# Moving the routing's way-back arithmetic into the second expert, and re-spacing the chunk preparation inside attention

## The chip, the cores and the metric

One Trainium2 chip; the program uses one of its cores. The metric is the device time of one execution in microseconds (us). The profile of one execution gives, beside the span from the first to the last instruction, what each engine did: PE is TensorE (PEld its weight loads), DVE is VectorE, ACT is ScalarE, POOL is GpSimd and SP is SyncE, which here issues DMAs only.

## What is computed

Two blocks over x of shape (2, 1024, 256), each adding a token mixer and a feed-forward part to the residual:

```python
x = x + attention(conditioned_linear(x, cond_8))           # 2 heads of 128, causal, rotary on half of each head
x = x + moe_top2(glu_expert_per_batch_row(x, cond_8))      # 8 experts, top 2, capacity 640 tokens each
x = x + min_gru(gemma_moe(x, cond_8))                      # two chosen MLPs and a shared one per batch row
x = x + ternary_ffn(lora_linear(x, cond_8))
...
cap = int(N * K * CF / E)                                  # 640
top_v, top_i = jax.lax.top_k(x @ Wg.T, K)
gates = jax.nn.softmax(top_v, axis=-1)
exp_batches = zeros.at[flat_e, pos_safe].set(x[tok], mode='drop')
h = jnp.einsum('ecd,edf->ecf', exp_batches, W1)
inp, gate = jnp.split(h, 2, axis=-1)
exp_out = jnp.einsum('eci,eid->ecd', jax.nn.gelu(inp, approximate=False) * gate, W2)
gathered = exp_out[flat_e, jnp.minimum(pos_safe, cap - 1)]
out = jax.ops.segment_sum(jnp.where(keep, gates_f, 0.0)[:, None] * gathered, tok, num_segments=N)
```

## The kernel before, in words

**An order written out by hand.** `plan()` writes one list of units for each engine (`pe`, `act`, `dve`, `pool`, `sp`). `tensor_program`, `scalar_program`, `vector_program`, `pool_program` and `sync_program` walk these lists and put semaphore waits in front of each unit, so each engine works strictly in the order of its list. `weave(main, side)` advances the generator `side` by one step after each step of `main`; a bare `yield` in a side generator moves everything behind it one main step later. Most products are made of three matmuls (high x high, low x high, high x low), since each fp32 operand is split into a rounded part (`*_hi`, made by ACT) and the rest (`*_lo`, made by DVE or POOL).

**Attention.** The 2048 tokens are four chunks of 512 (`NCH`); chunks 0 and 1 are the first batch row. `attention(c)` runs 8 tiles (2 heads, 4 query tiles of 128). For a tile PE computes the scores `S`, DVE their row maximum (`max`, line 1514), ACT the exponential (`exp`, line 1220), DVE the reciprocal of the sum, POOL the normalization (`norm`, line 1838), PE the transposes `T` (line 974), ACT copies them out (`p_col`), and PE multiplies with the values for each pair of tiles (`PV`, line 983). `T` of a tile comes two tiles after its `S`. Between the tiles of one chunk the side generator prepares the next chunk: `rotated("k", c)` and `rotated("q", c)` compute two products (`same`, `kept`), ACT copies the part that is to be rotated (`same_in`, line 1193), SP swaps its halves by four DMAs (`swap`, line 1944), DVE multiplies with cosines (`cosines`, line 1497) and, when the swap has landed, the swapped half with sines (`sines`, line 1500), and DVE and POOL add half of the partitions each (`rope_1`, line 1509, and `rope_0`, line 1832). `value_tiles(c)` makes the values (`v`, then `v_row` on ACT, line 1208). `folded(1)` makes the folded weights of the second batch row (`fold`, `fold_hi`, `fold_lo`), and `later_input(2)` splits chunk 2 of x (`x0_hi` on ACT, line 1168, `x0_lo` on DVE, line 1482). `same`, `kept`, `v`, `fold`, `PV` and the output projection share a ring of two PSUM banks, so each waits until the one two places before has been read out.

**Routing and experts.** After the first expert layer the tokens are routed chunk by chunk. The last product, `inv`, gives the token of each slot; ACT copies it to integers (`slots`, line 1299), POOL gathers the rows of each expert by an indirect DMA (`gather`, line 1883), which also waits until SP's stores of all x rows (line 1956) have landed. PE transposes the gathered rows (`xe`, line 1051), ACT and DVE split them (`xe_hi`, line 1305, `xe_lo`, line 1663). While PE has nothing to do it runs idle matmuls (`spin`, line 924), counted by `SPIN`.

An expert has 8 up steps (2 halves of 320 tokens, 4 tiles of the hidden width) and 5 down steps. An up step is 12 matmuls on PE into two banks of a ring of four (`w1`), `gelu0` on ACT (line 1309), the product with the other half `prod1` on DVE (line 1670), `he_hi` on ACT (line 1315) and `he_lo` on DVE (line 1675). The first `w1` of step i+2 needs the bank that `gelu0` of step i has read, the second the one that `prod1` has read. A down step is `w2` into a ring of two banks, read by `yrow` on DVE (line 1682) and stored by SP. `coming_expert(e + 1)` is the side of expert e: six `wf_hi` on ACT (line 1296) and `wf_lo` on POOL, one behind each of the up steps 0 to 5, and five `xe` behind steps 6 to 10.

**The way back.** The results of the experts are fetched for each token by row numbers and multiplied with gates. `gap`, `gate_exp` (ACT exponential, line 1318), `back_rows`, `back_kept` and `back_gates` compute these; they are needed only when all experts are done. `pick1_sub`, `pick1_exp` (ACT exponential, line 1321), `pick1_norm` and `pick1_a` to `pick1_e` choose the two MLPs of the next layer. All of them are chains of tiny DVE operations (16 to 32 columns, each waits for the one before). In the kernel before, `gap` to `back_gates` stand between `slots` and the first gathered rows, and the six `pick1` groups from `pick1_norm` on behind `yrow` 0, 2 and 4 of experts 1 and 2.

Of the kernel before, what the change touches and what calls it, by code (L numbers as in the profile page):

```python
# [69 lines left out]
def weave(main, side, every=1):  # L70
    for n, _ in enumerate(main, 1):
        if n % every == 0:
            next(side, None)
        yield
    yield from side


def some(steps, n):
    for _ in range(n):
        if next(steps, "ended") == "ended":  # L80
            return
        yield


def chain(*steps):
    for s in steps:
        yield from s


def run(steps):  # L90
    for _ in steps:
        pass
# [5 lines left out]

SPIN = {"first scores": 12, "logits": 5, "slots": 8, "first rows": 27, "first tile": 30, "next tile": 7, "token MLP": 4}


def plan():

    pe, act, dve, pool, sp = [], [], [], [], []
# [13 lines left out]
    def spin(n, at):  # L120
        unit = ("spin", len(banks), n)
        banks[unit] = (at,)
        pe.append(unit)

    def product(ring, *unit):
        bank(unit, ring)
        pe.append(unit)
# [4 lines left out]
    def share_banks(long):  # L132
        use("score", [(0, 1), (2, 3)] if long else [(0,), (1,), (2,), (3,)])
        use("out", [(6,), (7,)])
# [6 lines left out]
    def split_input(c):  # L141
        act.append(("x0_hi", c))
        dve.append(("x0_lo", c))

    def folded(b):
        for a in range(2):
            for m in range(KD):
                product("out", "fold", b, m, a)
                act.append(("fold_hi", b, m, a))
                dve.append(("fold_lo", b, m, a))  # L150
                yield

    def later_input(c):
        split_input(c)
        yield
# [16 lines left out]
    def rotated(w, c):  # L172
        product("out", "same", w, c)
        act.append(("same_in", w, c))
        sp.append(("swap", w, c))
        yield
        product("out", "kept", w, c)
        act.append(("skip", w, c))
        dve.append(("cosines", w, c))
        yield  # L180
        if c == 1:
            yield
        dve.append(("sines", w, c))
        dve.append(("rope_1", w, c))
        pool.append(("rope_0", w, c))
        yield

    def value_tiles(c):
        for t in range(0, QT, 2):
            product("out", "v", c, t)  # L190
            act.append(("v_row", c, t))
            yield
# [6 lines left out]
    def advance(new=None):  # L199
        pairs, chunks = turned[:], project[:]  # L200
        old = normed.pop(0) if len(normed) > (1 if new else 0) else None
        if old:
            for g in groups(old[0], old[2]):
                product("turn", "T", *old, g)
                act.append(("p_col", *old, g))
        if new:
            product("score", "S", *new)
            dve.append(("max", *new))
        if old and old[2] % 2:
            turned.append(old)  # L210
        if new:
            act.append(("exp", *new))
        if scored:
            u = scored.pop(0)
            dve.append(("recip", *u))
            pool.append(("norm", *u))
            normed.append(u)
        if new:
            scored.append(new)
        yield  # L220
        for u in pairs:
            turned.pop(0)
            product("out", "PV", *u)
            act.append(("o_hi", *u))
            dve.append(("o_lo", *u))
            if u[1] == NH - 1 and u[2] == QT - 1:
                project.append(u[0])
            yield
        for c in chunks:
            project.pop(0)  # L230
            product("out", "out", c, 0)
            dve.append(("resid", c, 0))
            product("out", "out", c, 1)
            dve.append(("resid", c, 1))
            act.append(("x1_hi", c))
            dve.append(("x1_lo", c))
            yield

    def attention(c):
        for h in range(NH):  # L240
            for i in range(QT):
                yield from advance((c, h, i))
# [31 lines left out]
    pool.append(("wo_lo",))  # L274
    spin(SPIN["first scores"], 4)
    share_banks(False)
    run(weave(attention(0), chain(rotated("k", 1), rotated("q", 1), value_tiles(1))))
    pool.append(("ld_pack0", 0))
    share_banks(True)
    fold = folded(1)  # L280
    run(weave(attention(1), chain(some(fold, 2), later_input(2), fold, rotated("k", 2), later_input(3), rotated("q", 2), value_tiles(2))))
    share_banks(False)
    run(weave(attention(2), chain(rotated("k", 3), rotated("q", 3), value_tiles(3))))
    share_banks(True)
# [27 lines left out]
    def logits(c):  # L312
        spin(SPIN["logits"], 6)
        product("turn2", "lgT", c)
        act.append(("lg_row", c))
        routing.append(route_chunk(c))
        yield

    def route_chunk(c):
# [30 lines left out]
        if last:  # L350
            spin(SPIN["slots"], 6)
        if c == 0:
# [38 lines left out]
    while routing:  # L391
        routing = [g for g in routing if next(g, "ended") != "ended"]
    act.append(("slots",))
    dve.append(("gap",))
    dve.append(("pick1_sub",))
    act.append(("gate_exp",))
    act.append(("pick1_exp",))
    for s in ("back_rows", "back_kept", "back_gates"):
        dve.append((s,))


    use("work", [(0,), (1,), (2,), (3,)])
    use("turn3", [(4,), (5,)])
    use("down3", [(6,), (7,)])

    picks = ["pick1_norm", "pick1_a", "pick1_b", "pick1_c", "pick1_d", "pick1_e"]

    def turn_in(e, first=0, end=ST):
        for j in range(first, end):
            product("turn3", "xe", e, j)  # L410
            act.append(("xe_hi", e, j))
            dve.append(("xe_lo", e, j))
            yield

    def coming_expert(e):
        if e == 1:
            yield from turn_in(0, FIRST_HALF, ST)
        yield from split_expert(e)
        if e + 1 == G:
            pool.append(("ld_mlp", 0))  # L420
        yield
        yield from turn_in(e)
# [12 lines left out]
    def down_expert(e):  # L435
        for j in range(ST):
            product("down3", "w2", e, j)
            dve.append(("yrow", e, j))
            if e and j % 2 == 0 and picks:
                dve.append((picks.pop(0),))  # L440
            yield

    def split_mlp(n):
# [12 lines left out]
    gather(0)  # L456
    spin(SPIN["first rows"], 6)
    run(turn_in(0, 0, FIRST_HALF))
    for e in range(G):
        expert = chain(up_expert(e), down_expert(e))  # L460
        if e + 1 < G:
            gather(e + 1)
            run(weave(expert, coming_expert(e + 1)))
        else:
            run(weave(expert, split_mlp(0)))


    def combine_tile(tt):
# [4 lines left out]
        if tt < QT:  # L473
            spin(SPIN["next tile"] if tt else SPIN["first tile"], 4)
        product("work", "yt", tt)
# [37 lines left out]
    run(combine_tiles(0, QT))  # L513
    spin(SPIN["token MLP"], 4)
    pool.append(("ld_mlp", 1))
# [1545 lines left out]
```

## Time and profile before

| | |
|---|---|
| time, median of 3 runs | 1012.08 us (1011.15 to 1014.09) |
| profiled execution, its own time | 1014.09 us |
| its span, first to last instruction | 1012.8 us |
| mean granted TensorE clock | 0.992 |
| PE busy | 959.8 us (95%) |
| DVE busy | 496.9 us (49%) |
| ACT busy | 436.5 us (43%) |
| POOL busy | 273.0 us (27%) |

The profiled execution is the slowest of the three runs; about 1.3 us of its time lie outside its span. The engine with the most busy time is PE, so what counts in any stretch is whether PE stands still there and for whom. All times in what follows are us from the start of the span.

### The profile page before, as it was taken

Reading aid. Unit: us, or ns where it says so; the run is one execution under the profiler, and the core shown is the slowest. Engines: PE = TensorE matmul, PEld = TensorE weight load, DVE = VectorE, ACT = ScalarE, POOL = GpSimd, SP = SyncE. Lnnn points to the kernel's source line nnn. Section 1 sums busy time; section 2 is a strip of 40 time slices with the busy share of each in tenths; the row PEclk is TensorE's granted clock in tenths of the full one; section 3 lists DMA queues with packets and bytes.
Section 4 is the critical chain, followed back from the end, with each engine's and each line's share of the span. In section 5 each row is a group of like instructions: output and inputs, shape, how many; then the busy total and the mean of one; then the engine's idle time right before and its main releaser. Section 6 shows DMA issues by size and latency. Waiting matters only on the chain.

```text
span 1012.8 us, 13230 instructions
## 1 busy us (share of the span) xinstructions
PE 959.8 (95%) x4938; PEld 787.5 (78%) x4938; DVE 496.9 (49%) x947; ACT 436.5 (43%) x819; POOL 273.0 (27%) x243
## 2 busy tenths in 40 slices
PE   5989999999889999989799999999999999998998
PEld 4667767777689999987487788888888888886786
DVE  5745453466545554444367533333333333688544
ACT  2555564413154444544234334244343342326675
POOL 1333221402156555536543004123041140100000
PEclk9999999899999999999899999999999999999999
DMA  7130001102224534440521300302003003000011
GB/s 260 43 104 21 22 2 62 74 22 84 101 56 124 137 118 128 120 151 32 192 53 42 125 1 0 125 1 84 41 1 125 0 1 125 1 1 0 2 41 42
DMA packets 21647, 67.48 MB, mean 67 GB/s; under 512 B 4496, under 2 KB 11920, under 8 KB 19280
## 3 DMA queue, kind: packets, MB, share of 16 engines
q1 hardware_dynamic: 16304, 38.83, 10.8%
q0 software_dynamic: 4704, 26.49, 9.0%
q10 hardware_dynamic: 576, 1.31, 0.4%
q8 instruction: 40, 0.66, 0.3%
q14 instruction: 23, 0.19, 0.1%
HBM read 55.09 MB, written 9.44 MB: 64 GB/s over the span
## 4 chain that ended last, share of the span: by engine, by line
PE 70%; DVE 13%; ACT 7%; issue 6%; DMA 3%; SPq 1%; another core or an unknown queue 0%; POOL 0%; DVEq 0%; ACTq 0%; POOLq 0%
PE banks L909 15%; PE banks L911 14%; PE banks L910 14%; PE banks L1098 4%; PE banks L1099 4%; PE banks L1097 4%; PE banks L983 3%; PE banks L967 2%; PE banks L1147 1%; PE banks L1146 1%; PE banks L1133 1%; PE banks L1134 1%; DVE hidden L1670 1%; PE banks L974 1%; ACT mlp_hi L1334 1%
## 5 line engine op out<-in xcount | busy, mean ns | idle before, releaser
L909 PE MATMUL banks<-input_hi,mlp_hi 128*128 128x512 f32 x384 | 154.2, 402 | 3.7 <-DVE input_lo L1706 3.7
L911 PE MATMUL banks<-input_hi,mlp_lo 128*128 128x512 f32 x384 | 153.3, 399 | 0.0
L910 PE MATMUL banks<-input_lo,mlp_hi 128*128 128x512 f32 x384 | 153.0, 398 | 0.0
L1902 POOL TENSOR_TENSOR mlp_lo<-weight_stage,mlp_hi 128x768 fp32r<-128x768 f32 x40 | 73.6, 1841 | 242.2 <-ACT mlp_hi L1334 242.2
L1349 ACT CAST hidden_hi<-hidden 128x512 fp32r<-128x512 f32 x96 | 59.8, 623 | 177.6 <-DVE hidden L1716 109.0
L1722 DVE TENSOR_TENSOR hidden_lo<-hidden,hidden_hi 128x512 fp32r<-128x512 f32 x96 | 66.5, 693 | 71.7 <-ACT hidden_hi L1349 71.7
L1716 DVE SCALAR_TENSOR_TENSOR hidden<-banks,L_expert_weight,gelu 128x512 f32<-128x512 f32 x64 | 48.1, 751 | 101.6 <-PE banks L911 101.3
L1872 POOL TENSOR_TENSOR ffn_w_lo<-weight_stage,ffn_w_hi 128x512 fp32r<-128x512 f32 x48 | 62.1, 1296 | 112.2 <-ACT ffn_w_hi L1296 112.2
L909 PEld LDWEIGHTS banks<-input_hi,mlp_hi 128*128 128x128 f32 x384 | 72.7, 189 | 20.8 <-DVE residual L1701 4.1
L911 PEld LDWEIGHTS banks<-input_hi,mlp_lo 128*128 128x128 f32 x384 | 72.8, 190 | 17.2
L909 PE MATMUL banks<-expert_in_hi,ffn_w_hi 128*128 128x320 f32 x256 | 82.0, 320 | 4.2 <-DVE hidden L1670 2.2
L910 PEld LDWEIGHTS banks<-input_lo,mlp_hi 128*128 128x128 f32 x384 | 73.1, 190 | 16.6
L1343 ACT ACTIVATE gelu<-banks 128x512 f32<-128x512 f32 x96 | 57.6, 600 | 65.2 <-PE banks L911 65.1
L910 PE MATMUL banks<-expert_in_lo,ffn_w_hi 128*128 128x320 f32 x256 | 79.7, 311 | 0.0
L911 PE MATMUL banks<-expert_in_hi,ffn_w_lo 128*128 128x320 f32 x256 | 79.6, 311 | 0.0
L1098 PE MATMUL banks<-hidden_lo,mlp_hi 128*128 128x512 f32 x192 | 75.3, 392 | 0.0
L1097 PE MATMUL banks<-hidden_hi,mlp_hi 128*128 128x512 f32 x192 | 75.1, 391 | 0.0
L1099 PE MATMUL banks<-hidden_hi,mlp_lo 128*128 128x512 f32 x192 | 75.1, 391 | 0.0
L909 PEld LDWEIGHTS banks<-expert_in_hi,ffn_w_hi 128*128 128x128 f32 x256 | 48.6, 190 | 7.3 <-ACT gelu L1309 3.6
L909 PE MATMUL banks<-ffn_w_hi,expert_hidden_hi 128*128 128x256 f32 x160 | 48.0, 300 | 3.8 <-DVE y_rows L1682 3.5
L1675 DVE TENSOR_TENSOR expert_hidden_lo<-hidden,expert_hidden_hi 128x320 fp32r<-128x320 f32 x64 | 33.9, 530 | 34.1 <-ACT expert_hidden_hi L1315 34.1
L1315 ACT CAST expert_hidden_hi<-hidden 128x320 fp32r<-128x320 f32 x64 | 29.5, 461 | 48.3 <-DVE hidden L1670 46.7
(295 smaller groups left out, 2113.0 us busy)
## 6 DMA issues: line engine op xcount, KB each, us to landing
weight_stage<-in_packF SPq DMA_DIRECT2D x8, 1536.0 KB, 7.3
weight_stage<-in_shared SPq DMA_DIRECT2D x2, 3072.0 KB, 10.7
expert_output<-y_rows SPq DMA_DIRECT2D x40, 128.0 KB
weight_stage<-in_cond_w SPq DMA_DIRECT2D x4, 512.0 KB, 9.7
residual<-in_xT SPq DMA_DIRECT2D x4, 512.0 KB, 11.2
first_half_swapped<-first_half SPq DMA_DIRECT2D x32, 64.0 KB, 2.0
routed_input<-x_rows SPq DMA_DIRECT2D x16, 128.0 KB, 1.7
weight_stage<-in_ffn_w SPq DMA_DIRECT2D x2, 1024.0 KB, 8.3
```

The lines of the kernel that those rows point to most:

```text
L909: pe.matmul(o, wh, dh, start=(i == 0), stop=False)
L910: pe.matmul(o, wh, dl, start=False, stop=False)
L911: last = pe.matmul(o, wl, dh, start=False, stop=(i == len(terms) - 1))
L1097: pe.matmul(o, dh[:, i, ms], hiD[r][:, :], start=first, stop=False)
L1098: pe.matmul(o, dh[:, i, ms], loD[r][:, :], start=False, stop=False)
L1099: last = pe.matmul(o, dl[:, i, ms], hiD[r][:, :], start=False, stop=final)
L1343: act.activation(gelu_t[n % 2][:, :], bank(("gu", *key, 0)), ACT.Gelu_apprx_tanh, bias=0.0).then_inc(done)
L1349: act.copy(hiD[n % 4][:, :], prod_t[n % 2][:, :]).then_inc(done)
L1716: dve.scalar_tensor_tensor(prod_t[m % 2][:, :], o, wsel[:, n // 3, n % 3:n % 3 + 1], gelu_t[m % 2][:, :], ALU.mult, ALU.mult).then_inc(done)
L1722: dve.tensor_tensor(loD[m % 4][:, :], prod_t[m % 2][:, :], f(hiD[m % 4][:, :]), ALU.subtract).then_inc(done)
L1872: pool.tensor_tensor(lo, src, f(hi), ALU.subtract).then_inc(done)
L1902: pool.tensor_tensor(wDl[s][:, qs], stage[:, qs], f(wDh[s][:, qs]), ALU.subtract).then_inc(done)
```

## The change

Five edits, all in `plan()`:

1. In `rotated`, the empty step for chunk 1 is gone: `sines`, `rope_1` and `rope_0` of `k` and `q` of chunk 1 stand one tile step earlier.
2. `later_input(2)` moves from `attention(1)`, where it stood between the second and third `fold`, to `attention(0)`, between `rotated("k", 1)` and `rotated("q", 1)`.
3. `gap`, `pick1_sub`, `gate_exp`, `pick1_exp` and the three `back_*` groups leave the place between `slots` and the first gathered rows.
4. They and the six `pick1` groups form `way_back()`, woven into expert 1, one step behind each of its up steps: step 0 takes `gap`, `gate_exp`, `pick1_sub`, `pick1_exp`, `pick1_norm` and `back_rows`, steps 1 and 2 `back_kept` and `back_gates`, steps 3 to 7 `pick1_a` to `pick1_e`. The down steps of experts 1 and 2 lose the `pick1` groups.
5. `SPIN["first rows"]` is 22 instead of 27.

```diff
-SPIN = {"first scores": 12, "logits": 5, "slots": 8, "first rows": 27, "first tile": 30, "next tile": 7, "token MLP": 4}
+SPIN = {"first scores": 12, "logits": 5, "slots": 8, "first rows": 22, "first tile": 30, "next tile": 7, "token MLP": 4}
...
         dve.append(("cosines", w, c))
         yield
-        if c == 1:
-            yield
         dve.append(("sines", w, c))
...
-    run(weave(attention(0), chain(rotated("k", 1), rotated("q", 1), value_tiles(1))))
+    run(weave(attention(0), chain(rotated("k", 1), later_input(2), rotated("q", 1), value_tiles(1))))
...
-    fold = folded(1)
-    run(weave(attention(1), chain(some(fold, 2), later_input(2), fold, rotated("k", 2), later_input(3), rotated("q", 2), value_tiles(2))))
+    run(weave(attention(1), chain(folded(1), rotated("k", 2), later_input(3), rotated("q", 2), value_tiles(2))))
...
     act.append(("slots",))
-    dve.append(("gap",))
-    dve.append(("pick1_sub",))
-    act.append(("gate_exp",))
-    act.append(("pick1_exp",))
-    for s in ("back_rows", "back_kept", "back_gates"):
-        dve.append((s,))
...
-    picks = ["pick1_norm", "pick1_a", "pick1_b", "pick1_c", "pick1_d", "pick1_e"]
+    def way_back():
+        dve.append(("gap",))
+        act.append(("gate_exp",))
+        yield from pick1()
+
+    def pick1():
+        dve.append(("pick1_sub",))
+        act.append(("pick1_exp",))
+        dve.append(("pick1_norm",))
+        dve.append(("back_rows",))
+        yield
+        dve.append(("back_kept",))
+        yield
+        dve.append(("back_gates",))
+        yield
+        for s in ("pick1_a", "pick1_b", "pick1_c", "pick1_d", "pick1_e"):
+            dve.append((s,))
+            yield
...
             dve.append(("yrow", e, j))
-            if e and j % 2 == 0 and picks:
-                dve.append((picks.pop(0),))
             yield
...
-            run(weave(expert, coming_expert(e + 1)))
+            run(weave(weave(expert, way_back()) if e == 1 else expert, coming_expert(e + 1)))
```

## Rows read from the trace of the kernel before

**Rows 1.** The page, busy time, share and instructions of each engine

```profile
PE 959.8 (95%) x4938; PEld 787.5 (78%) x4938; DVE 496.9 (49%) x947; ACT 436.5 (43%) x819; POOL 273.0 (27%) x243
```

**Rows 2.** The chain that ended last, in attention of chunk 0: start, length, what

```profile
41.89 2.05 DMA first_half_swapped<-first_half
...
44.06 0.70 DVE times_sin L1500
...
46.42 0.59 ACT first_half L1193
...
48.84 2.02 DMA first_half_swapped<-first_half
...
53.36 0.78 ACT weight_stage L1220 x2
...
54.67 0.38 PE banks L953
```

**Rows 3.** Timeline of chunk 2's input split, ACT and DVE: start, length, instruction

```profile
63.47 1.05 ACT L1168 CAST input_hi<-residual 128x1024 fp32r<-128x1024 f32 x1
64.55 1.23 DVE L1482 TENSOR_TENSOR input_lo<-residual,input_hi 128x1024 fp32r<-128x1024 f32 x1 [0.36 <-ACT input_hi L1168]
```

**Rows 4.** Waits of PE from 57 to 100: total us, times, longest

```profile
PE banks L909 <- DVE folded_lo L1487: 1.1, 1, 1.1
PE banks L909 <- DVE input_lo L1524: 0.8, 1, 0.8
```

**Rows 5.** Timeline from slots to first rows: start, length, idle before, what ended it

```profile
273.45 6.00 PE L924 MATMUL banks<-earlier_token,identity_bf 128*128 128x512 bf16 x27
273.85 1.28 ACT L1318 ACT_TABLE_LOAD   x1
275.14 0.22 ACT L1318 ACTIVATE raw_gates<-largest_difference 128x16 f32<-128x16 f32 x1
275.50 0.97 POOL L1883 DMA_INDIRECT gathered<-routed_input,token_of_slot  x1 [18.79 <-DMA routed_input<-x_rows]
280.32 0.75 PE L1051 MATMUL banks<-identity,gathered 128*128 128x128 f32 x4 [0.87 <-DMA gathered<-routed_input,token_of_slot]
282.71 1.28 ACT L1309 ACT_TABLE_LOAD   x1
```

**Rows 6.** First rows, by window: busy PE, PEld, DVE, ACT, POOL, granted clock, DMA, GB/s

```profile
282.00:284.00 2.00, 1.03 (x5) 0.83 (x5) 0.42 (x1) 1.66 (x2) 1.69 (x2) 0.74 0.75 82
284.00:286.00 2.00, 2.00 (x9) 2.00 (x8) 0.00 (x0) 0.44 (x1) 1.40 (x2) 0.50 0.55 156
286.00:288.00 2.00, 2.00 (x14) 1.99 (x14) 0.70 (x2) 0.70 (x2) 1.34 (x2) 0.91 0.42 121
```

**Rows 7.** Timeline of one up step of expert 1, ACT, DVE, PE

```profile
313.07 0.46 ACT L1315 CAST expert_hidden_hi<-hidden 128x320 fp32r<-128x320 f32 x1 [0.67 <-DVE hidden L1670]
...
313.96 0.43 ACT L1309 ACTIVATE gelu<-banks 128x320 f32<-128x320 f32 x1
...
316.40 0.49 DVE L1670 TENSOR_TENSOR hidden<-banks,gelu 128x320 f32<-128x320 f32 x1 [0.42 <-ACT gelu L1309]
318.33 0.49 DVE L1670 TENSOR_TENSOR hidden<-banks,gelu 128x320 f32<-128x320 f32 x1 [0.42 <-ACT gelu L1309]
...
314.44 0.41 PE L909 MATMUL banks<-expert_in_hi,ffn_w_hi 128*128 128x320 f32 x1
```

**Rows 8.** Waits in the up steps of expert 1, from 309 to 324

```profile
PEld banks L909 <- ACT gelu L1309: 1.1, 5, 0.4
```

**Rows 9.** Timeline, first and last of `pick1_e`'s 8 operations, on DVE

```profile
357.57 0.15 DVE L1650 TENSOR_TENSOR tiny<-tiny 128x2 f32<-128x2 f32 x1
...
358.95 0.16 DVE L1655 SCALAR_TENSOR_TENSOR L_expert_weight<-tiny 128x2 f32<-128x2 f32 x1
```

**Rows 10.** Timeline where expert 1 turns to its down steps, DVE and PE

```profile
327.64 0.42 DVE L1682 COPY y_rows<-banks 128x256 f32<-128x256 f32 x1
...
328.12 0.39 PE L909 MATMUL banks<-ffn_w_hi,expert_hidden_hi 128*128 128x256 f32 x1
```

## The prediction, made before the changed kernel was run

> **What bounds the kernel now.** I read the page first: PE is busy 95% of the span [rows 1], so only stretches in which PE stands still can be shortened, and anything that makes PE stand still lengthens the kernel. Then I took the three places that the change touches, each by its timeline.
>
> *Attention of chunk 0.* The chain of waits does not run over PE's matmuls here. It runs over the rotation of chunk 1: k's swap lands at 43.94, `sines` runs at 44.06, `max` and `exp` of the next tile follow, then `same_in` of q ends at 47.01, q's swap lands 3.85 us later at 50.86, and behind it come `sines`, `max`, `exp`, `v_row` and at last PE's `v` at 54.67, for which PE had waited 1.5 us [rows 2]. So every us that q's `same_in` is later, PE is later too. In attention of chunk 1 PE waits 1.9 us in two places: for the last `fold_lo`, and for an `o_lo` that stands behind a split of x [rows 4].
>
> *Slots to first rows.* POOL's first gather starts when the stores of the x rows have landed, and PE's first transpose waits 0.87 us for that gather's rows although 27 idle matmuls had filled the time up to 279.45 [rows 5]. The two exponentials and their table load on ACT lie in this hole.
>
> *Expert 1.* An up step needs 12 matmuls on PE; at the 14 in 2.00 us of the third window of [rows 6] that is 1.7 us, but the steps come every 1.93 us (the two products on DVE at 316.40 and 318.33) [rows 7]. That is the loop `prod1`, `he_hi`, `wf_hi`, `gelu0`, next `prod1`: ACT and DVE take turns, in order. PE waits for `gelu0` five times in this stretch, 1.1 us [rows 8]: w1 of step 3 starts at 314.44, right behind the end of `gelu0` of step 1 at 314.39 [rows 7]. PE has no lead over ACT and DVE, though both are busy less than half of the time [rows 1]. Idle DVE time in the loop is 0.42 us ahead of each product [rows 7].
>
> **The change part by part.**
>
> *Edit 1 and 2, attention of chunk 0: +3.5 us.* With the empty step gone, `sines` of k stands ahead of the fourth tile's `max` instead of behind it. The swap still lands at 43.94 [rows 2], so DVE stands for some 2.3 us before it, and that `max`, which had run meanwhile, the reciprocal behind it and so the third tile's `norm` are queued behind the wait. `sines` takes 0.70 [rows 2], `rope_1` on half of the partitions no less, and with hand-overs `max` runs from about 45.6; its exponential takes 0.78 [rows 2]. Then comes the moved split: `x0_hi` on ACT, about 0.95 us net here as a 1.05 us instruction, and `x0_lo` on DVE, 1.1 net of 1.23 [rows 3], since ACT's `exp` of the fifth tile waits for a `max` behind `x0_lo`. `same_in` of q stands behind all that: 0.72 + 0.78 + 0.95 + 1.14 with 0.1 of hand-overs, 3.7 us later than before. The swap takes its 3.85 us again; the tail after it is `max` and `exp` of the seventh tile instead of the eighth (0.2 us shorter). PE resumes about 3.5 us later. Bounds: at least 1.7, the delay of the x split alone, if the early `sines` costs nothing; at most 3.5 and a fall of the clock. On PE the hole shows first as a wait of some 2.7 us for the third tile's `T` (from 44.5), later as one for `same_in` of q. Where PE had stood and run by turns at the first rows, the granted clock read 0.74, 0.50 and 0.91 in three windows of 2 us [rows 6]; 0.50 is 1.2 instead of 2.4 GHz, so it was low for 1.04 + 2.0 + 0.36 = 3.4 us, and a busy PE loses half of that, 1.7 us. One such fall in attention makes the upper end 5.2.
>
> *Edit 2, attention of chunk 1: -1.4 us.* The split is gone from between the folds and the last `fold` comes earlier than k's `same`, with a tile's scores between them. The wait of 1.1 for `fold_lo` goes; of the 0.8 I give back less than half, since `x0` of chunk 3 still stands in the way. Bounds: 0 and -1.9 [rows 4].
>
> *Edit 3 and 5, slots to first rows: 0.* The work taken out lay behind x's last store on DVE and behind `slots` on ACT, beside the gather's 5 us of DMA that sets the start of the transposes [rows 5]. Five spins fewer end 1.1 us earlier; PE waits 2.0 us instead of 0.9 for the same rows. Cover gone, price nothing, but the clock, which already falls in this place [rows 6], may fall sooner, later, twice or not at all: the bounds are -1.7 and +1.7. The table load for gelu stays: `ACT_TABLE_LOAD` at 282.71 was ahead of `gelu0`'s data and hidden [rows 5].
>
> *Edit 4, expert 1, ACT: +3.0 us.* Behind `he_hi` of step 0 ACT now switches the table to the exponential and back: two loads of 1.28 us, two exponentials in 0.3 us (one takes 0.22), and 0.1 twice for overlaps lost [rows 5]. `wf_hi` and `gelu0` of step 1, and so PE's w1 of step 3, stand behind it. No work covers it, as PE starts w1 of step 3 the moment this `gelu0` ends [rows 7]. After it PE is ahead by two steps, held by its four banks; the loop still takes 1.93 us, so nothing is made good. The lower bound is 0.4, the exponentials alone, if exp needs no table of its own beside gelu; the upper one 5.6, if each switch holds ACT for twice its load.
>
> The Trainium skill (ScalarE: Activation LUTs, What ACT_TABLE_LOAD costs) adds a drain of about 1.38 us to each load of 1.283, some 2.66 per switch. By that rule the two switches would cost 5.3 us and the sum would be 2.8 higher. The rows of this case show the next activation 0.01 us behind the load.
>
> *Edit 4, expert 1, DVE: +2.8 in the loop and +1.5 behind it.* A chain of tiny operations runs at 0.19 us each (8 in 1.54 us [rows 9]). They stand between `he_lo` of a step and the next product, where 0.42 us are idle; the rest is added to the loop. Step 0's groups lie beside ACT's table loads: 0. `back_kept` (3 operations, 0.6): +0.2. `back_gates` (2): 0. `pick1_a` (5, 1.0): +0.6. `pick1_b` (4, 0.8): +0.4. `pick1_c` (6, 1.2): +0.8. `pick1_d` (4) shares its place with `xe_lo`, which has used up the idle time: +0.8. Sum 2.8. `pick1_e` (8) stands ahead of the next `xe_lo` and of `yrow` 0, and PE's third `w2` needs the bank that `yrow` 0 reads: before, it started at 328.12, `yrow` ended at 328.06 [rows 10]. So +1.5, whole. Bounds for both together: 1.5, if PE's two `w2` steps ahead cover the loop's part, and 6.2, if all 32 operations behind step 0 count in full.
>
> *Edit 4, what is taken out:* 6 groups behind `yrow` in experts 1 and 2, mostly under running `w2`; I credit 0.1 us, bounds 0 and -0.5.
>
> **Sum.** 3.5 - 1.4 + 0 + 3.0 + 2.8 + 1.5 - 0.1 = 9.3 us. The profiled execution took 1014.1 us (span 1012.8 and 1.3 around it), so it would take 1023.4. The median of the runs is 2.0 lower, 1012.1, so I predict 1021.4 us. From that place on PE is the bound and the delay is handed down. All lower ends: 1.7 - 1.9 - 1.7 + 0.4 + 1.5 - 0.5 = -0.5; all upper ends: 5.2 + 1.7 + 5.6 + 6.2 = 18.7. Neither is likely.
>
> **Rivals.**
>
> *PE's lead absorbs it (faster).* In both places the delay sits on ACT and DVE; if PE really runs ahead of them (its starts in the profile are exact, its ends are modelled), delays up to that lead cost nothing. It decides from a lead of 3.5 us in attention and 7.3 in expert 1. Left are the savings: 1.9 in attention of chunk 1 and 0.5 in experts 1 and 2, and 0.9 if a gather no longer shares time with ACT's exponentials: -3.3, 1008.8 us. For it: DVE 49%, ACT 43% busy [rows 1]. Against it: PE's five waits for `gelu0` [rows 8] and the chain over the swaps [rows 2].
>
> *Given back (within 0.3%).* The delay is there, but waits of PE further down end at times of their own, for instance a hole ahead of the fourth expert, or falls of the clock are avoided (1.7 each). If two are, and half of the 7.3 us of expert 1 is covered, that is 9.3 - 3.4 - 3.6 = +2.3, 1014.4 us. No row shows a wait that is tied to anything but the work ahead of it.
>
> *No table switch.* Exp is served beside gelu: 9.3 - 2.6 = 6.7, 1018.8 us. The load ahead of `gelu0` at 282.71 came right after exponentials [rows 5], so gelu is not in exp's table; the converse is not shown.
>
> *The clock falls in the new holes.* PE stands about 3.1 us ahead of w1 of step 3 and 2.7 us in attention. In the expert the slower matmuls (3.4 us a step) would be hidden half by the slow loop; in attention not: +1.7, 1023.1 us; with the expert's other half 1023.9 us.
>
> *The switch runs the engine empty,* as long again as the load: +2.6, 1024.0 us. The 0.01 us behind a load [rows 5] speaks against it.
>
> **Chances.** Forecast 0.60; no table switch 0.08; clock 0.12; engine run empty 0.03; given back 0.10; lead absorbs it 0.07. A measurement tells about 0.3%, 3 us, from no change. Slower by more than that are the first four, 0.83; within 0.10; faster 0.07. The range 1014.5 to 1026.5 leaves out the absorbed case, half of the one given back and the far ends of the clock.
>
> **What would show it.** Right: a wait of DVE of about 2.3 us for the swap ahead of `sines` near 41.6; `same_in` of q near 50.1; PE's second `v` or last `PV` near 58; an `ACT_TABLE_LOAD` behind the first `he_hi` of expert 1 and a second ahead of the next `gelu0`; PE standing 3 us ahead of the fourth w1; products of steps 4 to 7 up to 2.7 us apart; `yrow` 0 about 7 us later against the expert's start. Wrong: if PE has more lead than its waits show, if the chain through ACT's `exp` is not what holds `same_in`, or if a clock phase moves more than 3 us.

## The result: slower by 16 us, and the profile after

| | before | after |
|---|---|---|
| median of the runs | 1011.72 us (1011.15 to 1014.09, 4 runs) | 1027.55 us (1026.24 to 1029.51, 4 runs) |
| profiled execution, its own time | 1014.09 us | 1020.33 us |
| its span | 1012.8 us | 1019.1 us |
| mean granted clock | 0.992 | 0.992 |

The ratio is 1.0163 (95% interval 1.0130 to 1.0197), +15.8 us between the medians. I had predicted 1021.4 us in a range from 1014.5 to 1026.5: slower was right, the size was not, and the time lies outside the range.

Two more executions of after are on record and not among its four, the profiled one (1020.33 us) and one of 1032.50 us; with them the median is the same. The profiled one is 6 us faster than any of the four. So I profiled the same kernel once more (the first experiment); that execution has a span of 1028.0 us and stands for the timed ones. Both are used below, as "after" and "the second profile of after". Where each stands against before, stage by stage (us by which the same instruction starts later, end of span last):

| instruction | before | after | second profile |
|---|---|---|---|
| last `PV` of chunk 3 | 171.9 | +6.2 | +5.8 |
| last `slots` | 273.6 | +3.3 | +3.1 |
| expert 1, first `prod1` | 312.5 | +1.6 | +2.9 |
| expert 1, last `prod1` | 325.9 | +12.3 | +13.6 |
| expert 1, last `yrow` | 333.0 | +15.8 | +16.3 |
| expert 2, last `yrow` | 357.2 | +13.9 | +14.9 |
| expert 7, last `yrow` | 475.7 | +11.7 | +14.9 |
| end | 1012.8 | +6.2 | +15.2 |

Attention and the up steps of expert 1 are where time is lost, as predicted, but expert 1 loses 13.4 to 14.2 us up to its last `yrow` where I had 7.3. The busy times of the page hardly show it: against [rows 1] PE has the same and DVE 7.7 us more, most of which turns out below to be waiting inside DVE's instructions. This is the page of after:

```profile
PE 959.4 (94%) x4933; PEld 787.8 (77%) x4933; DVE 504.6 (50%) x947; ACT 437.2 (43%) x820; POOL 271.5 (27%) x243
```

**Attention.** The timeline of after, DVE, ACT and PE in chunk 0 (start, length, instruction, idle before and what ended it), answers to [rows 2, 3]:

```profile
45.70 0.69 DVE L1506 TENSOR_TENSOR times_sin<-first_half_swapped,rope_sin 128x512 f32<-128x512 f32 x1 [2.81 <-DMA first_half_swapped<-first_half]
47.21 0.69 DVE L1520 TENSOR_REDUCE softmax_stats<-banks 128x1 f32<-128x512 f32 x1
...
49.76 1.23 DVE L1488 TENSOR_TENSOR input_lo<-residual,input_hi 128x1024 fp32r<-128x1024 f32 x1 [1.67 <-ACT input_hi L1174]
...
51.64 0.68 ACT L1199 ACTIVATE first_half<-banks,folded_bias 128x512 f32<-128x512 f32 x1
...
49.01 0.52 PE L980 MATMUL banks<-identity,weight_stage 128*128 128x128 f32 x3 [3.11 <-POOL weight_stage L1844]
59.86 1.78 PE L989 MATMUL banks<-probT,values 128*128 128x256 f32 x8 [0.91 <-ACT values L1214]
```

DVE stands 2.81 us for the swap, its `max` is queued behind `sines`, the split behind that, and `same_in` of q starts at 51.64 instead of 46.33 (in before it ended at 47.01), 5.3 us later, of which 1.2 us are a later start of this execution. In chunk 1 the wait for `folded_lo` did not go away, it moved ([rows 4]): in before a product with the folded weights waited for it, now the next `fold` does (line 943), and a wait for `same_in` takes the place of the one for `o_lo`. Waits of PE from 60 to 104, after:

```profile
PE banks L915 <- ACT first_half L1199: 1.9, 2, 1.7
PE banks L943 <- DVE folded_lo L1493: 1.1, 1, 1.1
```

**Expert 1.** ACT's timeline in after, behind the first `he_hi`, shows the two table loads:

```profile
315.11 1.28 ACT L1324 ACT_TABLE_LOAD   x1
316.41 0.21 ACT L1324 ACTIVATE raw_gates<-largest_difference 128x16 f32<-128x16 f32 x1
...
317.26 1.28 ACT L1315 ACT_TABLE_LOAD   x1
318.55 0.44 ACT L1315 ACTIVATE gelu<-banks 128x320 f32<-128x320 f32 x1
```

And this is DVE in the steps 0 to 5, and beside it POOL's `wf_lo` (two views, first DVE, then POOL):

```profile
314.05 0.49 DVE L1676 TENSOR_TENSOR hidden<-banks,gelu 128x320 f32<-128x320 f32 x1 [1.03 <-PE banks L917]
...
317.37 1.24 DVE L1634 TENSOR_SCALAR kept<-place 128x32 f32<-128x32 f32 x1
319.19 0.49 DVE L1676 TENSOR_TENSOR hidden<-banks,gelu 128x320 f32<-128x320 f32 x1 [0.34 <-ACT gelu L1315]
...
320.82 1.26 DVE L1639 TENSOR_SCALAR largest_difference<-raw_gates 128x16 f32<-128x16 f32 x1
322.40 0.49 DVE L1676 TENSOR_TENSOR hidden<-banks,gelu 128x320 f32<-128x320 f32 x1
...
324.03 1.28 DVE L1643 TENSOR_TENSOR route_gates<-kept,raw_gates 128x32 f32<-128x32 f32 x1
...
326.84 1.27 DVE L1430 TENSOR_TENSOR tiny<-tiny 128x16 f32<-128x16 f32 x1
...
330.38 0.17 DVE L1443 TENSOR_REDUCE tiny<-tiny 128x2 f32<-128x16 f32 x1
330.59 1.07 DVE L1444 TENSOR_SCALAR tiny<-tiny 128x2 f32<-128x2 f32 x1
...
333.58 0.17 DVE L1429 TENSOR_REDUCE tiny<-tiny 128x2 f32<-128x16 f32 x1
333.79 1.08 DVE L1430 TENSOR_TENSOR tiny<-tiny 128x16 f32<-128x16 f32 x1
```

```profile
317.32 1.26 POOL L1878 TENSOR_TENSOR ffn_w_lo<-weight_stage,ffn_w_hi 128x512 fp32r<-128x512 f32 x1 [3.47 <-ACT ffn_w_hi L1302]
320.77 1.28 POOL L1878 TENSOR_TENSOR ffn_w_lo<-weight_stage,ffn_w_hi 128x512 fp32r<-128x512 f32 x1 [2.19 <-ACT ffn_w_hi L1302]
323.98 1.27 POOL L1878 TENSOR_TENSOR ffn_w_lo<-weight_stage,ffn_w_hi 128x512 fp32r<-128x512 f32 x1 [1.94 <-ACT ffn_w_hi L1302]
326.80 1.28 POOL L1878 TENSOR_TENSOR ffn_w_lo<-weight_stage,ffn_w_hi 128x512 fp32r<-128x512 f32 x1 [1.54 <-ACT ffn_w_hi L1302]
330.34 1.29 POOL L1878 TENSOR_TENSOR ffn_w_lo<-weight_stage,ffn_w_hi 128x512 fp32r<-128x512 f32 x1 [2.27 <-ACT ffn_w_hi L1302]
333.54 1.29 POOL L1878 TENSOR_TENSOR ffn_w_lo<-weight_stage,ffn_w_hi 128x512 fp32r<-128x512 f32 x1 [1.91 <-ACT ffn_w_hi L1302]
```

Lay the two beside each other. In each step from 0 to 5 exactly one tiny operation takes 1.07 to 1.28 us instead of 0.17 to 0.2, and it ends with POOL's instruction: 320.82 + 1.26 = 322.08 against 320.77 + 1.28 = 322.05; 330.59 + 1.07 = 331.66 against 330.34 + 1.29 = 331.63. The two reductions that ran at 330.38 and 333.58, with POOL under way, took 0.17. The six long ones make up 6.1 of the 7.7 us that DVE is busy longer. In the steps 6 and 7, without a `wf_lo`, no tiny operation is long. The products, 1.93 us apart in [rows 7], come 5.14, 3.21, 2.83, 3.53, 3.19, 3.57 and 2.64 us apart.

PE stands for all that. The three longest waits of its timeline in after:

```profile
319.04 0.41 PE L915 MATMUL banks<-expert_in_hi,ffn_w_hi 128*128 128x320 f32 x1 [1.60 <-ACT gelu L1315]
329.31 0.41 PE L915 MATMUL banks<-expert_in_hi,ffn_w_hi 128*128 128x320 f32 x1 [1.05 <-DVE hidden L1676]
338.30 0.44 PE L1057 MATMUL banks<-identity,gathered 128*128 128x128 f32 x2 [3.00 <-DVE expert_in_lo L1669]
```

In this execution PE had come late into expert 1: its first w1 starts 2.1 us ahead of the first product, in before 3.9. In the second profile it is 3.9 again, and the wait ahead of the fourth w1 is whole:

```profile
320.38 0.42 PE L915 MATMUL banks<-expert_in_hi,ffn_w_hi 128*128 128x320 f32 x1 [2.99 <-ACT gelu L1315]
```

In after the granted clock falls to half, 1.2 GHz, behind the hole in attention and at the end of expert 1 (busy time by window as in [rows 6]):

```profile
50.00:54.00 4.00, 4.00 (x17) 3.15 (x15) 2.44 (x6) 2.61 (x9) 1.05 (x2) 0.64 0.07 16
...
338.00:342.00 4.00, 2.68 (x17) 2.35 (x18) 3.23 (x14) 1.00 (x3) 1.38 (x2) 0.70 0.56 84
342.00:346.00 4.00, 4.00 (x20) 4.00 (x20) 1.66 (x5) 0.74 (x2) 0.94 (x1) 0.50 0.43 108
```

### The profile page after: what moved, and what is told of

Same layout as the page of the kernel before. It is cut to its first block, busy times and chain, and to the rows that moved or that the text cites. A ratio compares the mean times of both kernels' runs of the same rounds, so it can differ in the third digit from the quotient of the medians.

```text
span 1019.1 us, 13222 instructions
## 1 busy us (share of the span) xinstructions
PE 959.4 (94%) x4933; PEld 787.8 (77%) x4933; DVE 504.6 (50%) x947; ACT 437.2 (43%) x820; POOL 271.5 (27%) x243
## 4 chain that ended last, share of the span: by engine, by line
PE 69%; DVE 14%; ACT 6%; issue 4%; DMA 4%; SPq 1%; DVEq 0%; POOL 0%; ACTq 0%; POOLq 0%
PE banks L915 14%; PE banks L917 14%; PE banks L916 14%; PE banks L1104 4%; PE banks L1103 4%; PE banks L1105 4%; PE banks L989 3%; PE banks L973 2%; PE banks L1153 1%; PE banks L1152 1%; PE banks L1139 1%; PE banks L1140 1%; PE banks L980 1%; PE banks L943 1%; DVE hidden L1676 1%
## 5 line engine op out<-in xcount | busy, mean ns | idle before, releaser
L915 PEld LDWEIGHTS banks<-input_hi,mlp_hi 128*128 128x128 f32 x384 | 72.2, 188 | 17.5 <-issue 1.1
L916 PEld LDWEIGHTS banks<-input_lo,mlp_hi 128*128 128x128 f32 x384 | 72.5, 189 | 16.5
```

The lines of the kernel that those rows point to most:

```text
L915: pe.matmul(o, wh, dh, start=(i == 0), stop=False)
L916: pe.matmul(o, wh, dl, start=False, stop=False)
```

## The experiments

Every kernel was timed in five rounds against the kernel before on the same chip, whose median was 1011.68, 1012.41 and 1011.86 us in the three groups of four; the third group ran on another chip than the first two. "+x" is the ratio's distance from 1 times that median, with its 95% interval. The changed kernel itself was timed in the first group alone (+16.5), so a comparison with it from the other groups goes over the kernel before. Each also left one profile.

**The same kernel again.** No edit.

> The changed kernel again, to see where its executions differ: the profiled one took 1020.3 us, the timed ones 1026 to 1030 us. If the profiled one was lucky at the combine stage (it came into it 11.7 us late and left it 6.3 us late), a typical profile shows about 11 us at the start of the token MLPs. If the clock is the reason, its low stretches add up to some 12 us more than 17. If the starts of the first transfers are, the delay is there before the first scores. Median expected 1027.

Ratio 1.0163 (1.0134 to 1.0193), median 1028.68. The profile came into the token MLPs 15.2 us late. What sets it apart from the first profile of after is in the stage in which the experts' results are combined. Waits of PE there, in before (475 to 508), then in after (487 to 515), then in the second profile (489 to 524):

```profile
PE banks L909 <- DVE input_lo L1706: 3.7, 1, 3.7
```

```profile
PE banks L915 <- DVE input_lo L1712: 0.6, 1, 0.6
```

```profile
PE banks L915 <- DVE input_lo L1712: 3.6, 1, 3.6
```

The first profile was short of 3 us of a wait that before and the second one both have; it also had no fall of the clock there, where the other two had one of 6.8 us. So it was a lucky execution, and the +15.8 of the medians, +16.5 in this second measurement, is the change's price. Why this wait was short that once stays open.

**Attention alone**, edits 1 and 2 on the kernel before.

> The kernel before with edits 1 and 2 alone. My prediction: +3.5 - 1.4 = +2.1 us. The trace of the changed kernel reads +5.1 us net of the later start (3.4 of holes, 1.7 of a fall of the clock at 49.5, nothing won in chunk 1), so +3.4 to +5.1. A rival by which the spread of the changed kernel comes from attention would have +8 or more here.

Ratio 1.0045 (1.0027 to 1.0063): +4.6 us (2.7 to 6.4). PE's waits in chunk 0 and 1 are those of after to 0.1 us, and the clock falls for 3.4 us at 48.6. That is within what the trace had said, and twice my sum.

**The way back alone**, edits 3, 4 and 5.

> The kernel before with edits 3, 4 and 5 alone. My prediction: +7.3 us. The trace of the changed kernel reads +14.2 us between the first product of expert 1 and that of expert 2, 4.1 of which come back by the end of the experts: +10, if the combine stage gives nothing back, +5 if it does. With att the two should add up to the changed kernel, +15.8.

Ratio 1.0112 (1.0082 to 1.0143): +11.3 us (8.3 to 14.5). With attention's 4.6 it makes 15.9; the two halves add up. Its steps of expert 1 are those of after to 0.02 us.

**POOL out of the way.** In the changed kernel POOL's `wf_lo` of expert 2 works on 8 columns only, so the low part of that expert's weights is not computed.

```diff
+                if e == 2:
+                    if q < 4:
+                        lo, src, hi = lo[:, 0:8], src[:, 0:8], hi[:, 0:8]
+                    else:
+                        lo, src, hi = lo[:, :, 0:8], src[:, :, 0:8], hi[:, :, 0:8]
                 pool.tensor_tensor(lo, src, f(hi), ALU.subtract).then_inc(done)
```

> The changed kernel, with POOL's six wf_lo of expert 2 (the ones that run beside the tiny operations) working on 8 columns instead of 256 or 512; that expert's low weights are then wrong, the rest is the same. Theory: six tiny DVE operations took 1.07 to 1.28 us instead of 0.17 because each waited until POOL's wf_lo, which runs at the same time, was done. Then here all take about 0.17 to 0.25, the products of expert 1 come 2.1 to 2.9 us apart and the kernel is about 6 us faster than the changed one. Rival: the long operations have a reason of their own (form, semaphores, the time of the first use): they stay at 1.1 to 1.3 us and the time at that of the changed kernel.

Ratio 1.0109 (1.0080 to 1.0139): +11.0, 5.5 us less than the changed kernel in the same group (4.9 between the two medians); its slowest run, 1024.58 us, is faster than the fastest of the changed kernel, 1027.16. DVE's timeline, operations that had been long:

```profile
319.97 0.18 DVE L1634 TENSOR_SCALAR kept<-place 128x32 f32<-128x32 f32 x1
...
323.42 0.18 DVE L1639 TENSOR_SCALAR largest_difference<-raw_gates 128x16 f32<-128x16 f32 x1
...
325.54 0.20 DVE L1643 TENSOR_TENSOR route_gates<-kept,raw_gates 128x32 f32<-128x32 f32 x1
...
327.47 0.19 DVE L1430 TENSOR_TENSOR tiny<-tiny 128x16 f32<-128x16 f32 x1
```

Same program order, same operations, all six short. So the length of POOL's instruction beside them is the cause. The products here are 5.13, 2.14, 1.92, 2.48, 2.30, 2.65 and 2.65 us apart. The sum of the differences to after is 4.84: that is the price of the collision, of five operations, as the first lies under the table loads (5.14 and 5.13).

**No table loads in expert 1**, the exponentials stay at their old place.

```diff
     act.append(("slots",))
+    dve.append(("gap",))
+    dve.append(("pick1_sub",))
+    act.append(("gate_exp",))
+    act.append(("pick1_exp",))
...
-        dve.append(("gap",))
-        act.append(("gate_exp",))
         yield from pick1()
...
-        dve.append(("pick1_sub",))
-        act.append(("pick1_exp",))
         dve.append(("pick1_norm",))
```

> The changed kernel, but gap, pick1_sub, gate_exp and pick1_exp are left where they were, between slots and the first gathered rows; the other groups stay in expert 1. There are then no two table loads in expert 1. My term for ACT was +3.0, and the traces read 5.13 us between the first two products of expert 1 instead of 1.93, +3.2. But without the switch the first long DVE operation, which the switch had covered, is in the open: about 1.2 us. So 2.0 to 3.0 us faster than the changed kernel: +13 against before. Rival (the switch runs under other work): +16.

Ratio 1.0139 (1.0119 to 1.0160): +14.1, which is 2.4 less than the changed kernel had in the group before. The two intervals overlap, so the times alone don't show that the switch costs anything; the trace does. The first product interval is 3.43 us instead of 5.14, and DVE's timeline has the first collision in the open, now with another operation of the chain (DVE, then POOL):

```profile
316.52 0.17 DVE L1631 RECIPROCAL tiny<-tiny 128x2 f32<-128x2 f32 x1
316.72 1.08 DVE L1632 TENSOR_TENSOR tiny<-tiny 128x16 f32<-128x16 f32 x1
...
316.48 1.28 POOL L1878 TENSOR_TENSOR ffn_w_lo<-weight_stage,ffn_w_hi 128x512 fp32r<-128x512 f32 x1 [3.42 <-ACT ffn_w_hi L1302]
```

The reciprocal, of one operand, started under POOL's instruction as well and was not held.

**Edit 1 alone.**

> The kernel before with edit 1 alone (sines of chunk 1 one tile earlier). My terms: DVE waits 2.3 us for the swap ahead of sines of k, same_in of q is 0.72 + 0.78 = 1.5 us later; so +1.5 against before. A rival by which the early sines costs nothing, since the split of x is what delays same_in: 0.

Ratio 1.0020 (1.0002 to 1.0038): +2.0 (0.2 to 3.8). PE waits 2.4 us for `norm` and 0.5 for a split, where in before it waited 1.5 for `v_row` and 0.4 for `norm`: 1.0 more, and one fall of the clock (3.4 us at 49.3, worth 1.7).

**Edit 2 alone.**

> The kernel before with edit 2 alone (split of chunk 2 moved ahead of rotated q of chunk 1). My terms: +2.1 in chunk 0, -1.4 in chunk 1: +0.7. What the trace of edits 1 and 2 together shows (nothing won in chunk 1, a fall of the clock in the hole): +2 to +4.

Ratio 1.0046 (1.0029 to 1.0062): +4.7 (2.9 to 6.3). Waits of PE from 40 to 104 in this kernel:

```profile
PE banks L908 <- ACT first_half L1192: 3.8, 3, 1.9
PE banks L936 <- DVE folded_lo L1486: 1.1, 1, 1.1
```

So the move of the split alone costs as much as both edits, more than either figure that I had expected: nothing is won in chunk 1, and the clock falls twice in chunk 0 (0.60 granted from 38 to 42, 0.57 from 52 to 56). The first of these falls begins at 38.8, before any engine has come to an instruction that the edit moves, so it is not the edit's. The prices of the two edits alone, 2.0 and 4.7, don't add up to the 4.6 of both; with their intervals they could come near it, and no run shows what they share.

**The picks spread out**, on the kernel before.

```diff
-            if e and j % 2 == 0 and picks:
+            if e and j == ST - 1 and picks:
```

> The kernel before, with the six pick1 groups behind the last yrow of experts 1 to 6 instead of behind yrow 0, 2 and 4 of experts 1 and 2. In the changed kernel, where they are gone from expert 2, its down steps took 1.4 to 1.9 us less than before; I had credited 0.1. The cause by the rows: pick1_c (6 operations) delays an xe_lo and the yrow behind it, and PE's w2 stands 1.5 us for it. Theory: -1.5 to -2 against before, and the down steps of expert 2 take 7.1 instead of 9.0 us. Rival (the hole has another cause, for instance late rows): no change.

Ratio 1.0063 (1.0044 to 1.0082): +6.4 us, where I had expected 1.5 to 2 us faster. Both halves of this are of use. The down steps of expert 2 are 1.4 us shorter, as expected: in before PE has this wait there (348 to 358), and in this kernel and in after it has none.

```profile
PE banks L909 <- DVE y_rows L1682: 1.4, 1, 1.4
```

But the picks name the first MLP, and its weights are loaded while expert 7 runs; with the row numbers ready later, PE stands 9.2 us in expert 7 (waits of PE, 434 to 475):

```profile
PE banks L909 <- ACT gelu L1309: 9.2, 1, 9.2
```

ACT's splits of the MLP's weights stand ahead of that `gelu0`. That the late row numbers are what delays them is argued from the order of the program, not tested by itself.

**The tiny operations behind the last `wf_lo`**, in the changed kernel.

```diff
         dve.append(("pick1_norm",))
+        yield from [None] * 6
         dve.append(("back_rows",))
```

> The changed kernel, with everything of the way back behind pick1_norm held back by six up steps, so that back_rows stands behind up step 6 and the rest behind step 7 and the down steps, where POOL has no wf_lo. Theory (each long tiny operation waits for POOL's wf_lo): all take 0.17 to 0.25 us, the up steps 2 to 6 of expert 1 take 1.93 again, and of the 4.8 us of the waits and the 2.6 us of the tiny operations themselves in the loop nearly all goes; pick1_c in a down step costs 1 to 1.5 again. So 6 to 8 us faster than the changed kernel, +8 to +10 against before. Rival (the operations cost what they cost wherever they stand): no change.

Ratio 1.0096 (1.0064 to 1.0127): +9.7, 6.8 less than the changed kernel had in the first group. The same 34 operations, six steps later, take 0.16 to 0.25 us each. The 6.8 hold both the waits for POOL and the operations' own time in the loop; the up steps 2 to 6 are back at 1.93 us.

**Both out: POOL's split and the table loads.**

> Both at once: POOL's wf_lo of expert 2 on 8 columns and the exponentials at their old place. If the terms add up, what is left of the changed kernel's delay is attention (4.6), the tiny operations themselves in the loop (2.6), pick1_e (1.4), less 1.4 for the picks gone from expert 2: +7.2 against before, and the products of expert 1 are 1.9 to 2.7 us apart. A rival with a further cost in expert 1 that I have not seen: +10 or more.

Ratio 1.0064 (1.0039 to 1.0089): +6.5 (3.9 to 9.0) against the 7.2 of the terms. Nothing else of size is hidden in expert 1.

**Edit 5 alone.**

> The kernel before with edit 5 alone, 22 idle matmuls instead of 27. My term: 0, bounds -1.7 and +1.7 by a fall of the clock.

Ratio 1.0002 (0.9986 to 1.0018): +0.2 us. No change, as my term had it.

**A shorter loop**, on the kernel before: ACT's `wf_hi` ahead of `he_hi`.

```diff
                 act.append(("gelu0", e, h, i))
                 dve.append(("prod1", e, h, i))
+                yield
                 act.append(("he_hi", e, h, i))
                 dve.append(("he_lo", e, h, i))
-                yield
```

> The kernel before, with ACT's wf_hi of each up step between gelu0 and he_hi instead of behind he_hi, to take it out of the loop prod1, he_hi, wf_hi, gelu0. Without POOL in the way PE would be the bound at 1.77 us a step instead of 1.93: 0.16 by 42 steps, 6.7 us faster. But wf_lo of POOL then starts with he_hi and runs when he_lo (two operands in SBUF) wants to start; if he_lo waits for it, a step takes at least 1.30 + 0.5, so 1.8 to 1.9 us, and he_lo shows 1.2 to 1.3 us instead of 0.49: 2 to 5 us faster.

Ratio 0.9944 (0.9922 to 0.9967), median 1007.27: 5.7 us faster than before, the fastest kernel of this study. Timeline of DVE, then POOL, in expert 1:

```profile
315.73 0.49 DVE L1670 TENSOR_TENSOR hidden<-banks,gelu 128x320 f32<-128x320 f32 x1
316.74 0.78 DVE L1675 TENSOR_TENSOR expert_hidden_lo<-hidden,expert_hidden_hi 128x320 fp32r<-128x320 f32 x1 [0.52 <-ACT expert_hidden_hi L1315]
317.49 0.49 DVE L1670 TENSOR_TENSOR hidden<-banks,gelu 128x320 f32<-128x320 f32 x1
```

```profile
315.88 1.30 POOL L1872 TENSOR_TENSOR ffn_w_lo<-weight_stage,ffn_w_hi 128x512 fp32r<-128x512 f32 x1 [0.47 <-ACT ffn_w_hi L1296]
```

A step takes 1.76 us instead of 1.93, and PE has no wait from 309 to 326. `he_lo`, two operands in SBUF, takes 0.78 instead of 0.49 and ends 0.34 us behind POOL (317.18): it waits. The kernel before had kept the two apart for the most part: 57 of its 64 `he_lo` take 0.49, and the seven that start under a `wf_lo` take 0.82 to 0.85. `prod1`, of which one operand is in PSUM, is not held: in before 48 of the 64 start under a `wf_lo`, and all take 0.49.

## Why the prediction was wrong, step by step

| term | predicted | measured |
|---|---|---|
| edits 1 and 2, attention | +2.1 | +4.6 |
| edits 3 and 5 | 0 | +0.2 (edit 5) |
| ACT, the table switch | +3.0 | +3.2 |
| DVE, tiny operations in the loop | +2.8 | +2.6 and 4.8 of waits for POOL |
| `pick1_e` ahead of `yrow` 0 | +1.5 | +1.5, and 1.2 to 2.0 in down steps at the lower clock, in the two profiles of after |
| picks taken out | -0.1 | -1.4 |

**The step that failed is the first of edit 4 on DVE: "a chain of tiny operations runs at 0.19 us each" [rows 9].** [rows 9] are of a down step, in which POOL only issues gathers. The new place lies beside POOL's `wf_lo` of 1.3 us, once in each of the steps 0 to 5, and there one operation of each step takes 1.07 to 1.28 us. I priced 32 operations by a duration and asked only what DVE had queued; I did not ask which engine works beside them and on which memory. 4.8 of the 6.5 us between forecast and result (9.3 and 15.8) are this. Even my upper bound for the term, 6.2, counted the operations in full at 0.19. The trace of before had the answer, in those seven `he_lo` and for the same helper's operations in the routing, beside a `wf_lo` of the same kind. The timeline of DVE, then of POOL, before:

```profile
242.64 0.19 DVE L1423 TENSOR_REDUCE two_largest<-logits_but_first 128x4 f32<-128x32 f32 x1
242.86 0.87 DVE L1424 TENSOR_TENSOR route_tmp<-logits_but_first,two_largest 128x32 f32<-128x32 f32 x1
243.76 1.20 DVE L1425 TENSOR_TENSOR route_tmp<-route_tmp,eight_minus_expert 128x32 f32<-128x32 f32 x1
```

```profile
242.38 2.52 POOL L1872 TENSOR_TENSOR ffn_w_lo<-weight_stage,ffn_w_hi 128x512 fp32r<-128x512 f32 x2 [4.09 <-ACT ffn_w_hi L1296]
```

Line 1424 takes 0.19 us in its other runs of this form; here two operations in a row are held, one by each of POOL's two.

The Trainium skill has the rule (SBUF — State Buffer, Who interferes with whom): VectorE and GpSimd share a pair of ports under an exclusive lock, and whichever issues first holds it for its whole instruction. A VectorE operation with two SBUF inputs contends with a GpSimd instruction that reads SBUF, and so does one in a mode that uses both ports, which `tensor_scalar` can enter; a `tensor_reduce`, or an operation with at most one SBUF input outside such a mode, does not. The rows here agree: the long ones are `TENSOR_TENSOR` with both inputs in SBUF and `TENSOR_SCALAR`; reductions and the reciprocal at 0.17 and `prod1` at 0.49 ran beside POOL. That the `TENSOR_SCALAR`s were in such a mode no row shows.

**ACT was right.** Two loads of 1.28, the products 5.13 apart instead of 1.93, +3.2 for the +3.0; PE stood 2.99 us ahead of the fourth w1 in the second profile and in the way back alone. [rows 8], which I had read as PE's waits for `gelu0`, are those of its weight loads (PEld); that PE had no lead all the same is shown by this wait. The load costs its own length and no more in the new place too: gelu started at 318.55, 0.01 us behind the load's end at 318.54. The rule of a drain of 1.38 us per load (the Trainium skill, ScalarE: Activation LUTs, What ACT_TABLE_LOAD costs) would have made the interval 7.9 by an estimate (5.13 and twice 1.38); the measurement decides, and the rival in which the switch runs the engine empty falls. So does "no table switch".

**DVE's own part was right, once POOL is out:** the intervals without it exceed 1.93 by 0.2, 0, 0.5, 0.4, 0.7 and 0.7; I had 0.2, 0, 0.6, 0.4, 0.8 and 0.8. `pick1_e` too: from the last `prod1` to `yrow` 0 it is 3.20 us (338.16 to 341.36) instead of 1.75.

**Attention, chunk 0: the chain was right,** the waits of DVE near 2.3 (2.81), `same_in` near 50.1 (51.64, of which 1.2 is a later start), PE's wait for `T` (3.11 for 2.7). Of the 3.5 us PE itself lost 2.5 (waits of 3.11 and 0.91 against 1.52 in before); a fall of the clock, which I had only in a rival at 0.12 for attention and expert together, added 1.7. **Chunk 1 was wrong:** "the wait of 1.1 for `fold_lo` goes". It went to the next `fold`, at the same 1.10, and PE waited 1.65 for a `same_in` that stood behind `later_input(3)` and a `max` and `exp`: +0.8 instead of -1.4. I had asked who waited, and not who would wait next.

**The clock** moved more than a rival of 0.12 had it, and only part of it can be put down to the change. In expert 1 six of the seven profiles with edit 4 have a low clock (0.50): 6.8 us from 339.6 in after, 3.4 from 321.8 and 6.8 from 338.9 in the second profile, 3.4 from 317.9 in the way back alone; the seven without edit 4 have none there. But the kernel without table loads has none either, though its PE stands 3.0 us at the end of the up steps too. In chunk 0 all nine profiles with an attention edit have a fall and the five without have none; yet in three of the nine (edit 2 alone, no table loads, both out) one begins at 38.8 to 39.2, before anything that the edits move, and in the latter two none follows behind the hole near 49. So that the new holes bring the falls is likely and not shown.

The changed kernel also lacks a fall: from 194 to 202 the granted clock was 0.57 in before and 1.00 in both profiles of after, and the delay there falls from 6.2 to 3.3 us. All five profiles of kernels without the attention edits (the one before and four experiments) have a fall that begins between 194 and 197; of the seven with both edits six have none and one has it at 201; edit 1 alone has it at 199, edit 2 alone at 203. Whether before's other executions have that fall the profiles can't tell; the one profiled was its slowest of three.

**Taken out, -0.1:** mis-sized. `pick1_c` in expert 2 had cost PE 1.4 us, in a stretch in which I had read no rows.

**The rivals.** PE's lead absorbs nothing: it falls. "Given back" was real in one execution (the first profile) and not in the timed ones.

By the terms the sum is 4.6 + 0.2 + 3.2 + 2.6 + 4.8 + 1.5 + 1.2 - 1.4 = 16.7, against 15.8 and 16.5 measured (the two medians' distance and the rerun's ratio); with the 2.0 it is 17.5, and without any clock term 15.5. The profile of the way back alone has no low clock in its down steps, and its terms, 10.9, stand against 11.3 measured. A little comes back in expert 6 (0.9 us in after and in the way back alone, 0.3 in the second profile), where DVE waits 6.6 us for a store in before and 5.9 in the second profile.

## What to carry to other kernels

An operation's duration belongs to its place: when small VectorE operations move, look at what GpSimd does in the new place, and search the old trace for the same line at its longest, not its mean. A wait that "goes" needs a name for who waits next. The same reading also found a gain: taking a split out of the loop in which ACT and DVE take turns was worth 5.7 us in the kernel before, although one operation of the loop then waits for GpSimd.

## What the runs showed of the hardware that was not expected

- A DVE operation on 16 columns (0.17 us) took 1.27 us beside a POOL instruction of 1.28 that had begun 0.04 us earlier (326.84 and 326.80), and ended 0.03 us behind it. Reductions under the same kind of POOL instruction were not held.
- The wait is inside the instruction's own duration: no list of waits names POOL for it.
- Executions of the changed kernel took 1029.51 us and 1020.33 us at the same mean clock of 0.992. Before's spread in the first group, 1009.0 us at a mean clock of 0.996 and 1017.7 at 0.988, is about what these clocks make of 1012 us by an estimate (0.008 of it, 8 us).
